# A two-layer vision transformer on one core: the routing products ahead of the second group of heads, and a new merge of the two images' stages

## What was changed

The wait of `route` for the second group of heads is dropped, and the second group waits for VectorE to have read the logits (`logit_ready`) in place of the sum of the tokens (`xsum_ready`); so `route` now stands between `att3` and `att4`. The list of stages and the merge are laid out anew: image 1 is 30 stages behind instead of 28, `turn3` of the other image, `norm1`, `turn2`, `proj`, `load`, the maxima (`max`) and the output products of the second feed-forward (`out1`) stand elsewhere among the other stages. Nothing is added to the work of an engine or taken from it.

```diff
-FLOW = ("""hid0_0 hid0_1 hid0_2 out0_0 out0_1 stat3 norm3 turn3 stat1 norm1 qk1_0 qk1_1 v1 turn1 q0 v0 max0
-        max1 max2 max3 max4 max5 maxT s0 p0 o0 att0 att1 stat2 norm2 att2 att3 turn2 att4 att5 att6 att7
-        att8 att9 att10 att11 att12 att13 route x0 proj x1 stat4 norm4 tok0 turn4 tok1 load hid1_0 hid1_1
+FLOW = ("""hid0_0 hid0_1 hid0_2 out0_0 out0_1 stat3 norm3 turn3 stat1 qk1_0 qk1_1 v1 norm1 turn1 q0 v0 max0
+        max1 max2 max3 max4 max5 maxT s0 p0 o0 stat2 att0 att1 norm2 turn2 att2 att3 route att4 att5 att6
+        att7 att8 att9 att10 att11 att12 att13 proj x0 stat4 x1 load tok0 norm4 turn4 tok1 hid1_0 hid1_1
         hid1_2 out1_0 out1_1""")
...
-B_FIRST = 28
-MERGE = ("aaabarbbrbbababbbabbbbbaabaraababbbbabbaabbbbaabbaabaabaabbabaabaaababaaaaabaaar"
-         "aarbrbaaarbbbbaabaabbaabbaaababbababbababbb")
+B_FIRST = 30
+MERGE = ("aaabrbabbaabbrrbbbarbbbbabaaaaabbbabbbrbarabbaarbababaabaabababbaabaaabbaaabaaaa"
+         "baaaaaabbbbbaabaabbaaababababbababbababbbbb")
...
                 elif name == "route":
                     pe.wait_ge(xsum_ready[p], it + 1)
-                    if not isinstance(it, int) or it:
-                        pe.wait_ge(heads_ready[p], GROUPS * it - 1)
...
                         if gr == 1 and not (isinstance(it, int) and it == PAIRS - 1):
-                            pe.wait_ge(xsum_ready[p], it + 2)
+                            pe.wait_ge(logit_ready[p], it + 2)
```

More of the change, by code:

```diff
@@ L106 @@
 HEADS_BANK = [2, 3, 2]
+ROUTE_FIRST = True
 TURN_BANK = {1: 0, 2: 3, 3: 0, 4: 0}
```

## What the kernel has to compute

```python
h = tokens(x, W, b, class_token, pos_embed)
h = h + attn0(layernorm(h))            # one head of width 192
h = h + ffn0(layernorm(h))             # routed: one of 3 experts per image
h = h + attn1(layernorm(h))            # 12 heads of width 16, then a projection
h = h + ffn1(layernorm(h))             # patches: plain; 6 class rows: routed pairs of atoms

def ffn0(x):                           # the routing that the change moves
    scores = softmax(mean(x, axis=1) @ Wg.T)     # 3 logits per image
    e = argmax(scores)
    return scores[e] * (gelu(x @ W1[e] + b1[e]) @ W2[e] + b2[e])

def attn1(x):                          # the heads
    q, k, v = (x @ w_qkv.T).reshape(n, 197, 3, 12, 16)...
    return softmax(q @ k.T * 16**-0.5) @ v @ w_proj.T + b_proj
```

## Baseline

| what | value |
|---|---|
| time, median of 3 runs | 2952.97 us (2951.82 to 2953.84) |
| the profiled execution's own time | 2958.09 us |
| its span in the profile | 2956.3 us |
| TensorE matmuls busy | 2754.3 us, 93% |
| VectorE busy | 1971.1 us, 67% |
| ScalarE busy | 1389.7 us, 47% |
| GpSimd busy | 542.3 us, 18% |
| DMA, share of 16 engines | 26.4% |
| granted TensorE clock, mean | 0.964 |

### One profiled run, no edit

How to read it: one execution, slowest core, us unless ns; L and a number is a source line. 1 busy time by engine, 2 the same in 40 slices (tenths; PEclk the granted TensorE clock), 3 DMA queues, 4 the chain that set the end, 5 groups by cost and what they waited for, 6 DMA issues and landing times.

```text
span 2956.3 us, 64499 instructions
## 1 busy us (share of the span) xinstructions
PE 2754.3 (93%) x23190; PEld 2556.5 (86%) x23190; DVE 1971.1 (67%) x4840; ACT 1389.7 (47%) x2902; POOL 542.3 (18%) x1002
## 2 busy tenths in 40 slices
PE   5799999999999999999999999999999999999868
PEld 4689888988898889889988998899889988988766
DVE  4466776677667666776776667767766777677534
ACT  1345454545554454445445544554555455544421
POOL 1121122122121211221122112211221122111100
PEclk9789999999999999999999999999999999999978
DMA  4313221322232223222322232222213322221230
GB/s 118 115 57 95 92 69 65 94 92 70 81 94 92 62 72 94 91 70 81 94 76 65 86 94 79 76 88 92 69 65 94 93 68 83 93 77 61 72 100 6
DMA packets 101375, 238.87 MB, mean 81 GB/s; under 512 B 24950, under 2 KB 78471, under 8 KB 90316
## 3 DMA queue, kind: packets, MB, share of 16 engines
q1 hardware_dynamic: 101324, 238.18, 26.4%
HBM read 164.70 MB, written 13.82 MB: 60 GB/s over the span
## 4 chain that ended last, share of the span: by engine, by line
PE 76%; DVE 18%; issue 3%; DMA 1%; SPq 1%; ACT 1%; POOL 0%; DVEq 0%; POOLq 0%; ACTq 0%
PE banks L697 24%; PE banks L675 21%; PE banks L734 17%; DVE inv L1124 7%; PE banks L842 5%; PE banks L753 2%; PE banks L715 2%; DVE sums L1122 2%; DVE stats L1007 2%; DVE hx L1020 2%; DVE xnT L1045 1%; DVE hx L1097 1%; PE banks L860 1%; PE banks L638 1%; DVE headT L1126 1%
## 5 line engine op out<-in xcount | busy, mean ns | idle before, releaser
L609 POOL TENSOR_TENSOR var_eps<-moments,eps 99x2 f32<-99x2 f32 x256 | 50.4, 197 | 2204.8 <-DVE moments L1012 2204.8
L1113 DVE TENSOR_REDUCE nmax<-banks 99x4 f32<-99x788 f32 x384 | 361.0, 975 | 128.3 <-PE banks L842 128.0
L1296 ACT ACTIVATE probs_rest<-banks 99x396 f32<-99x396 f32 x512 | 228.7, 500 | 157.8 <-PE banks L860 150.2
L860 PE MATMUL banks<-q_stack,shared 128*99 128x198 f32 x1536 | 257.2, 278 | 30.1 <-ACT probs_first L1296 26.8
L675 PE MATMUL banks<-tok_wT,xT 128*99 128x192 f32 x1536 | 274.7, 330 | 1.8 <-ACT xT L1252 1.8
L1124 DVE RECIPROCAL inv<-sums 128x198 f32<-128x198 f32 x192 | 267.2, 1392 | 6.7
L734 PE MATMUL banks<-fc_wT,hidT 128*99 128x192 f32 x1536 | 270.6, 326 | 0.0
L734 PE MATMUL banks<-w_sb,hidT 128*99 128x192 f32 x1536 | 270.5, 326 | 0.0
L860 PEld LDWEIGHTS banks<-q_stack,shared 128*99 128x99 f32 x1536 | 181.1, 165 | 102.2 <-ACT probs_rest L1296 49.0
L697 PE MATMUL banks<-tokT,fc_wT 128*128 128x198 f32 x1920 | 251.0, 281 | 1.6 <-ACT tokT L1261 1.2
L675 PEld LDWEIGHTS banks<-tok_wT,xT 128*99 128x99 f32 x1536 | 244.9, 168 | 3.2 <-DVE xT L1030 2.3
(11 more groups left out here) (192 smaller groups left out, 5294.8 us busy)
## 6 DMA issues: line engine op xcount, KB each, us to landing
shared<-w_split SPq DMA_DIRECT2D x64, 1152.0 KB
xin<-in_x_dram SPq DMA_DIRECT2D x32, 1176.0 KB
w_sb<-in_L_ffn_W_dram SPq DMA_DIRECT2D x64, 576.0 KB, 5.6
q_stack<-hi SPq DMA_DIRECT2D x128, 148.5 KB, 2.5
shared<-hi SPq DMA_DIRECT2D x128, 148.5 KB, 2.5
q_stack<-low SPq DMA_DIRECT2D x64, 148.5 KB, 2.5
shared<-low SPq DMA_DIRECT2D x64, 148.5 KB, 2.7
out_dram<-hx SPq DMA_DIRECT2D x64, 73.5 KB
```

The source lines that it names most:

```text
L860: last = t_.matmul(b[s % 2][0:R, kt * SP_:(kt + 1) * SP_], k_stack[p][:, s, kt * R:(kt + 1) * R], q_stack[p][:, s, :], start=True, stop=True)
L1113: v.tensor_reduce(nmax1[p][:, :, 2 * j:2 * j + 2].rearrange("p t h -> p h t"), src, AX, ALU.max, negate=True).then_inc(nmax1_ready[p], 1)
L1296: s_.activation(ring(p, s).rearrange("p k s -> p (k s)"), b[s % 2][0:R, 0:T * SP_], ACT.Exp).then_inc(p1_ready[p], 1)
```

## Forecast, written ahead of the run

TensorE was taken to bound the kernel nearly everywhere, with VectorE filling the runs of heads. 20 us won less 5 us of new waits gave -15 us, so 2938 us, range 2918 to 2958.

## On the chip

Run time went up by 1.8%.

| | before | after |
|---|---|---|
| time, median of 4 runs | 2952.39 us (2950.28 to 2953.84) | 3005.29 us (3001.99 to 3007.66) |
| ratio | 1 | 1.0177, 95% interval 1.0161 to 1.0192 |
| span of the profiled execution | 2956.3 us | 3000.2 us |
| granted clock, mean | 0.964 | 0.952 |

The change makes the kernel slower by 1.8%, 52.9 us between the medians. The two traces differ by 43.9 us, and what follows accounts for those.

A forecast was written before the change was run, and what follows sets the result against it.

The forecast's parts named there:

- The wait of the routing products for the second group of heads, 25.0 us, goes: Image 0's run of heads: TensorE's wait ahead of the routing products, 25.0 us in 32 times, once a turn, surely disappears.
- 20 of the 25 us are won: Image 0's run of heads: VectorE's part of `turn3'` now precedes the second group, so the wait doesn't simply pass on; -20 us.
- New waits cost 0.1 to 0.2 us a turn: At `turn2'` straight behind the hidden stages and `turn3'` four heads behind its normalisation: new waits, about 5 us in all.
- The prediction's way to the slower side: Moved `turn2'`, `turn3'` and earlier `norm3'` cost 0.5 to 0.7 us a turn each, gain halves: about 2985 us; slower, chance 0.15.

## Looking back

### Why the prediction was wrong

The kernel got slower by 52.9 us (2952.4 to 3005.3 us), where 15 us less were forecast. **The main cause is TensorE's clock.** In 28 turns of the loop the changed kernel ran 150.2 us at 1.2 GHz instead of 2.4 (half clock), the kernel before 81.9 us. What a turn takes above a turn at full clock rose from 0.80 to 1.89 us, 30.5 us over the 28 turns, and about 27 of them are the clock. That is the larger part of the 43 us that the two traces differ by in these turns. The rest are waits: a turn without half clock takes 84.51 us instead of 84.06 us (12.6 us in all), and in eight turns a copy of GpSimd, of the next image's pixels, holds up VectorE by 0.42 us ahead of `turn3` (3.4 us). That the clock is a cause, and not a sign of the waits, is shown by unread products (matmuls whose results nothing reads) in TensorE's runs of heads, the two stretches of a turn where it works between waits. Eight of them an image left the turn of the kernel before at 84.1 us, cut its half clock from 81.9 to 17.1 us and made it 20 us faster (2932.9 us); the changed kernel got 36 us faster by the same products (2969.5 us).

- **"The wait of the routing products for the second group of heads, 25.0 us, goes": right.** It went; of the 25.0 us, 2.4 are one wait near the end of the program, in both kernels, and were never to be won. Where the routing products and their wait had been, the stretch is 0.80 us a turn shorter. With the routing stage alone put back, the changed kernel took 3102.4 us; so in this layout the move itself isn't what costs.
- **"20 of the 25 us are won": wrong.** From the third head's scores (`att2`) to the end of the turn of image 1's tokens (`turn1'`), image 0's stretch went from 15.42 to 14.87 us, and 0.34 us of that is `turn2`, which only moved ahead of it: 0.2 us a turn, 6 us in all. VectorE was busy over 90% of the run of heads both before and after. Its groups (2.2 us each), normalisations and remainders take as long in any order, and by this reading the TensorE stages taken out of the stretch (the routing products, the transposes `x0`) had been cover for it. `x0` can't stand ahead of the projection any more once the routing stage is early, since by the code it writes the bank from which VectorE still reads the third group.
- **"New waits cost 0.1 to 0.2 us a turn": the term was mis-sized most.** They cost 0.47 us ahead of `turn2'`, 0.50 us ahead of `turn1` (whose `norm1` the change put behind the value products; the prediction left it out), 0.53 us ahead of `x1` (now one short stage behind `x0`; left out too), and in image 0's run 0.54 us, where ScalarE sat idle 0.8 us for the logits ahead of its next exponentials, and 0.52 us, where the last group of heads waited for exponentials that `turn3'` had covered before. That is 2.56 us a turn of losses against 1.73 us of gains elsewhere in the turn; with small changes of other stages it makes +0.45 us. So at full clock the changed kernel lost 12.6 us where 15 were to be won: of the miss against the forecast, the waits make about as much as the clock. The prediction's way to the slower side had the moved `turn2'` and `turn3'` cost 0.5 to 0.7 us each. `turn2'` did, 0.47 us; ahead of `turn3'` no wait was added at full clock, and the other losses came at stages that it didn't name.
- **The waits don't add up.** With the exponential of the logits moved out of the run, with `norm1` back ahead, or with `turn2'` back, each aimed-at wait went as measured (0.54, 0.50, 0.46 us), and each time the turn without half clock got longer, not shorter: 85.60, 85.61 and 85.03 us against 84.51 us. In each of the three, 0.42 us are the copy of GpSimd, which there met VectorE in nearly every turn; without it the turns are still 0.67, 0.68 and 0.10 us longer. A waiting time on TensorE is what shows of one chain through VectorE, GpSimd and ScalarE.
- **The clock was taken as unchanged: the step that failed behind the main cause.** The page before shows a mean granted clock of 0.964, and the trace turns at 0.98; the prediction had no term for it. Thin work makes it fall here: every stretch at half clock within the 28 turns begins in a run of heads or right behind it, and the unread products there took most of it away. Where the run of heads falls in time seems to matter too: in the changed kernel the long stretch at half clock (10.2 us, begun just ahead of `turn3'`) came in 9 of 28 turns, and it went when each turn was made 0.86 us longer, by 0.45 us of unread products far from the heads and 0.42 us of the copy (half clock 20.5 us, time 2976.8 us, 28.5 us less with more work). The same products made the kernel before 17 us slower, as their work does. By the Trainium skill, "TensorE: Matmul & The Clock Gate", Part 1, the monitor that sets this clock runs on its own time and doesn't start with the kernel; the trace agrees as far as it goes, as the same order of work in the changed kernel had no half clock in some turns and 13.7 us in others. The Trainium skill, "TensorE: Matmul & The Clock Gate", Terms, prices it as the time at reduced clock x (1 - K/N), here one half. By that estimate it would cost 75 us after and 41 us before, 34 apart, near the 27 to 30 us read from the turns; each alone is too high, as the turns above a turn at full clock make 53 and 22 us.

What stays open: which feature of the new order makes it lose more at its own turn length. It isn't the length alone, since the kernel before, brought to 84.50 us, had 75.1 us at half clock; and it isn't the routing stage. It isn't the copy of GpSimd alone either: it came in eight of the nine turns with the long stretch, but with the longer turn it came in 27 of 28 turns and the long stretch in none. The three layouts with one stage put back or moved out had 71.7, 99.0 and 177.5 us at half clock, each with another turn length, so they don't tell it apart.

### What to carry to other kernels

In a loop where a second engine fills a stretch, TensorE's stages inside it are cover and not cost: find by the busy time of the stretch which engine sets its length before counting a wait as won, and count for every stage moved what now stands between it and its producer. In a periodic kernel split the turns by granted clock first and compare the turns at full clock; a new order is judged by them and by its half-clock time separately, since a turn 1.0% longer at full clock came with a kernel about 1% faster here. After every edit, look also at the stages far from it: a copy on GpSimd that began 0.08 us earlier beside a piece of VectorE's cost 0.42 us a turn in six versions of the changed kernel. Where TensorE has to wait in short pieces anyway, unread products of the right size are a cheap test of the clock, and gave the kernel before 0.7%.

### What the runs showed of the hardware

- More work made both kernels faster: 512 matmuls in the runs of heads took 20 us off the kernel before and 36 us off the changed one.
- A copy of GpSimd can hold up a short instruction of VectorE. The last piece of `norm3` (99 x 64) took 0.30 us on VectorE where GpSimd's copy of the next image began 0.11 us behind it, and 0.68 us where the copy began 0.03 us behind it; VectorE's piece then ended 0.05 us after the copy. It moved `turn3` by 0.42 us, in eight of 28 turns of the changed kernel and in nearly all turns of each of its six versions, the one with the longer turn among them; that is why its turn is 85.4 us long and not 84.96 us. The kernel before has no copy there. The rows of GpSimd, and then of VectorE, in the kernel with the longer turn (start, us, what):

```profile
644.06 0.61 POOL L598 COPY xg<-xin 84x512 f32<-84x512 f32 x1
644.66 0.74 POOL L621 TENSOR_SCALAR hx<-hx,moments,rstd 99x64 f32<-99x64 f32 x1
645.27 0.60 POOL L598 COPY xg<-xin 84x512 f32<-84x512 f32 x1
```

```profile
644.61 1.31 DVE L1024 TENSOR_SCALAR hx<-hx,moments,rstd 99x192 f32<-99x192 f32 x3
```

The three pieces of VectorE together take 1.31 us there, against 0.89 us in a turn of the changed kernel without the collision. The Trainium skill, "SBUF — State Buffer", Who interferes with whom, says that an instruction of VectorE in one of its two-port modes contends with GpSimd for the port pair that they share, and that the one that issues first holds the pair for its whole instruction while the other is fully blocked. That VectorE's piece ended just behind the copy agrees with the blocking; that the first one to issue wins is not what the starts in the profile show, since the blocked piece began 0.03 us ahead of the copy.
